# Shorter lead between scores and weighted sums in a non-local attention layer, with the order around it rearranged

### What does this kernel compute?

```python
# layer 0, after GroupNorm; s = xf * sigmoid(gate of mean and std)
theta = einsum('oc,ncl->nol', theta_w, s) + theta_b
phi   = einsum('oc,ncl->nol', phi_w, s) + phi_b
g     = einsum('oc,ncl->nol', g_w, s) + g_b
attn  = softmax(einsum('nci,ncj->nij', theta, phi), axis=-1)
nl    = einsum('ncj,nij->nci', g, attn)
x     = x + s + (einsum('oc,ncl->nol', out_w, nl) + out_b)
# layer 1, after GroupNorm
q, k, v = split(w_qkv @ xn);  q = softmax over the 32 channels of a head;  k = softmax over positions
y     = w_out @ (context(k, v) applied to q) + b_out
x     = x + layer_norm_over_channels(y) * g
```

### Which lines change?

It does these things together.

- The lead of the scores over the weighing falls from 17 steps to 14, with the constants of all later stages. The DMAs of one cell now write all 128 partitions of 8 key tiles (runs of 1 KB) where they wrote 32 partitions of 32 tiles (runs of 4 KB); g's tiles take the matching order, and ScalarE waits for two cells per two quads in place of eight cells per unit.
- Theta's stores move ahead of the cell's sends and are bunched; the projections between the steps are ordered anew, and g is turned as soon as two chunks are copied, at steps 12 to 18.
- Exponentials and transposes of the last row's four cells come in every second step. The last 12 low parts are made on VectorE in place of GpSimd, and the last output product is split in two halves with its own x tile.
- Each of the 15 steps without scores holds four small float32 matmuls whose result nobody reads. The 16 such matmuls at the end of the layer become 7.
- The second layer's weights are loaded ahead of x1, rounded on ScalarE inside the first layer, and w_out is centred two chunks later.

```diff
@@ -94,20 +94,28 @@
     R1, R2, R3, STEPS = 4, 7, 9, 11
     RING = 8
     SLOTS = 5
-    LEAD = 17
-    EXP_LAG, FLIP_LAG, HIGH_LAG = 4, 5, 15
-    SUMS_AT, INV_AT, WEIGH_AT = 13, 22, 26
-    NL_AT, OUT_AT, RES_AT, AFFINE_AT = 35, 40, 42, 37
-    STORE_AT, FETCH_AT = 39, 43
-    TURN_AT = 13
+    LEAD = 14
+    EXP_LAG, FLIP_LAG, HIGH_LAG = 4, 5, 12
+    SUMS_AT, INV_AT, WEIGH_AT = 13, 20, 23
+    NL_AT, OUT_AT, RES_AT, AFFINE_AT = 32, 37, 39, 34
+    STORE_AT, FETCH_AT, FETCH_LAST_AT = 36, 40, 114
+    LAST_AFFINE_AT, LAST_SUMS_AT = 126, 136
+    HALF_HIGH_AT, HALF_LOW_AT, HALF_OUT_AT = 136, 137, 141
 
     BEFORE = (("phi", 0), ("theta", 0), ("phi", 1), ("phi", 2))
     BETWEEN = ((("phi", 3), ("phi", 4)), (("phi", 5), ("phi", 6)), (("phi", 7), ("theta", 1)),
-               (("g", 0),), (("g", 1),), (("theta", 2),), (("theta", 3), ("g", 2)),
-               (("g", 3), ("theta", 4)), (("theta", 5),), (("theta", 6), ("g", 4)), (("theta", 7),),
-               (("g", 5), ("g", 6)), (("g", 7),))
+               (("g", 0), ("g", 1)), (("theta", 2), ("theta", 3)), (("theta", 4), ("theta", 5)),
+               (("theta", 6), ("g", 2)), (("g", 3),), (("theta", 7),), (("g", 4),), (("g", 5),), (("g", 6),),
+               (("g", 7),))
+
+    TURNS = (12, 13, 14, 14, 15, 16, 17, 18)
+
+    STORES = {1: (2, 3), 2: (4, 5), 3: (6,), 5: (7,)}
+
+    IDLING = 4
     EARLY_LOW = 5
     KEPT = 6
+    DVE_LOW_FROM = CELLS - 12
     STAGED = 5
...
@@ -218,6 +232,12 @@
         slot = 2 * u % self.SLOTS
         return self.pT[:, slot:slot + 2, :, at, :].rearrange("p t a ... -> p (t a) ...")
 
+    def low_done(self, m):
+
+        if m < self.DVE_LOW_FROM:
+            return self.pl_ready, m + 1
+        return self.pl_late, m - self.DVE_LOW_FROM + 1
+
     def cell(self, n):
         return self.cells[:, n % self.RING, :]
 
...
@@ -237,6 +257,17 @@
             return self.th[:, b, 0, :], self.th[:, b, 1, :]
         return self.th_out[:, (b - 2) % self.STAGED, 0, :], self.th_out[:, (b - 2) % self.STAGED, 1, :]
 
+    def behind(self, s, lag):
+
+        last = CELLS - ROW_CELLS
+        if s - lag < last:
+            return [s - lag] if s >= lag else []
+        c, odd = divmod(s - lag - last, 2)
+        return [last + c] if not odd and c < ROW_CELLS else []
+
+    def turns(self, s):
+        return [i for i in range(NCK) if self.TURNS[i] == s]
+
     def between(self, s):
         return self.BETWEEN[s] if 0 <= s < len(self.BETWEEN) else ()
...
@@ -269,9 +300,10 @@
             if c == 0 and r >= self.SLOTS:
                 sp.wait_ge(self.pv_done, (r - self.SLOTS) // 2 + 1)
             sp.wait_ge(self.flipped, n + 1)
+            tiles = slice(c * CELL // P, (c + 1) * CELL // P)
             for a in range(P // QB):
-                sp.dma_start(self.pT[c * QB:(c + 1) * QB, r % self.SLOTS, a, :, :].bitcast(F32),
-                             self.cells[a * QB:(a + 1) * QB, n % self.RING, :].rearrange("p (k q) -> p k q", q=QB)
+                sp.dma_start(self.pT[:, r % self.SLOTS, a, tiles, :].bitcast(F32).rearrange("p k q -> p (k q)"),
+                             self.cells[a * QB:(a + 1) * QB, n % self.RING, :].rearrange("i (d x) -> i d x", d=P // QB)
                              ).then_inc(self.cell_sent[n % self.RING], 16)
 
         def fetch_theta(b):
@@ -285,16 +317,14 @@
             sp.dma_start(x1_d[b], self.xr[:]).then_inc(sh.x1_stored, 16)
 
         def fetch_x(b):
-            if 0 < b <= self.KEPT:
+            if b > 0:
                 sp.wait_ge(sh.x1_stored, 16 * b)
-            elif b > self.KEPT:
-                sp.wait_ge(self.res_done, KT * b)
             sp.dma_start(self.xr[:], x_v[:, :, tokens(b)]).then_inc(self.xr_loaded, 16)
 
         for n in range(CELLS):
+            for b in self.STORES.get(n, ()):
...
@@ -305,13 +335,21 @@
             b, at = divmod(n - self.FETCH_AT, BLOCK)
             if at == 0 and 0 <= b < self.KEPT:
                 fetch_x(b + 1)
+            if n == self.FETCH_LAST_AT:
+                sp.wait_ge(sh.scored, (NCK - 1) * BLOCK)
+                sp.dma_start(self.x_last[:], x_v[:, :, tokens(NCK - 1)]).then_inc(self.x_last_loaded, 16)
+        def load_x1(b):
+            sp.dma_start(xs[:, :, tokens(b)], x1_d[b]).then_inc(sh.x1_loaded if b < 4 else sh.x1_first, 16)
+
         for n in range(CELLS - self.RING, CELLS):
             sp.wait_ge(*self.sent(n))
-        sp.wait_ge(sh.scored, CELLS).then_inc(sh.ring_free, 1)
+        sp.wait_ge(sh.scored, CELLS)
+        load_weights()
         sp.wait_ge(sh.x1_stored, 16 * self.KEPT)
-        for b in range(self.KEPT):
-            sp.dma_start(xs[:, :, tokens(b)], x1_d[b]).then_inc(sh.x1_loaded, 16)
-        fetch_x(NCK - 1)
+        load_x1(4)
+        load_x1(5)
+        for b in range(4):
+            load_x1(b)
 
...
@@ -363,12 +401,11 @@
                 ins = pool.tensor_tensor(p, p.bitcast(F32), high.bitcast(F32), ALU.subtract)
             ins.then_inc(self.pl_ready, 1)
 
-        for m in range(CELLS):
+        for m in range(self.DVE_LOW_FROM):
             prob_low(m)
             b, at = divmod(m - (self.NL_AT - self.LEAD), BLOCK)
             if at == 0 and 0 <= b < NCK - 1:
                 out_low(b)
-        out_low(NCK - 1)
 
 
...
@@ -426,13 +463,13 @@
 
         def turn_g(i):
             if i == 0:
-                pe.wait_ge(self.g_copied, NCK)
                 pe.wait_ge(self.thl_ready, NCK)
+            pe.wait_ge(self.g_copied, i // 2 * 2 + 2)
             if i >= 2:
                 pe.wait_ge(self.gTl_ready, i - 1)
             for j in range(QUAD):
                 ins = pe.transpose(psM[:, i % 2, j * P:(j + 1) * P],
-                                   self.g_f[:, i * QUAD + j, :, :].rearrange("p c q -> p (c q)"), sh.ident[:])
+                                   self.g_f[:, i * QUAD + j, :], sh.ident[:])
             ins.then_inc(self.g_turned, 1)
 
         def scores(n):
...
@@ -471,7 +510,7 @@
 
         def weigh_low(m):
             u, j = divmod(m, UNIT_QUADS)
-            pe.wait_ge(self.pl_ready, m + 1)
+            pe.wait_ge(*self.low_done(m))
             for i in range(QUAD):
                 kt = j * QUAD + i
                 ins = pe.matmul(psO[:, u % 2, 0:UNIT], self.gT_h[:, kt, :], self.turned(u, kt),
...
@@ -502,6 +541,22 @@
                 three_pass(psM[:, k, :], self.wout_h[:, w], self.wout_l[:, w],
                            self.nl_h[:].rearrange("p t q -> p (t q)"), self.nl_l[:].rearrange("p t q -> p (t q)"),
                            True, True, low=(self.nll_ready, b + 1)).then_inc(self.out_mm, 1)
+
+        def output_half(h):
+            pe.wait_ge(self.nlh_ready, NCK + h)
+            if h == 0:
+                pe.wait_ge(self.rb_ready, UNITS)
+                pe.wait_ge(self.res_done, KT * (NCK - 1))
+            half = slice(h * UNIT, (h + 1) * UNIT)
+            for k in range(KT):
+                w = slice(k * P, (k + 1) * P)
+                pe.matmul(psM[:, k, half], self.wout_h[:, w], self.nl_h[:, h, :], start=True, stop=False)
+                pe.matmul(psM[:, k, half], self.wout_l[:, w], self.nl_h[:, h, :], start=False, stop=False)
+            pe.wait_ge(self.nll_ready, NCK + h)
+            for k in range(KT):
+                w = slice(k * P, (k + 1) * P)
+                pe.matmul(psM[:, k, half], self.wout_h[:, w], self.nl_l[:, h, :],
+                          start=False, stop=True).then_inc(self.out_mm, 1)
 
         pe.wait_ge(sh.consts, N_CONSTS)
         pe.wait_ge(self.x_piece[NCK - 1], 16)
...
@@ -519,12 +574,16 @@
         for s in range(CELLS + self.LEAD + 1):
             if s < CELLS:
                 scores(s)
+            if s == CELLS:
+                pe.wait_ge(self.evaced, CELLS - 1)
             for what, c in self.between(s):
                 projection(what, c)
-            if self.TURN_AT <= s < self.TURN_AT + NCK:
-                turn_g(s - self.TURN_AT)
+            for i in self.turns(s):
+                turn_g(i)
             if 0 <= s - self.LEAD < CELLS:
                 weigh_high(s - self.LEAD)
+            if s >= CELLS:
+                keep_clock(pe, psA[:, 1, 0:P], sh.grp[:], sh.ident[:], self.IDLING)
             if 0 <= s - self.LEAD - 1 < CELLS:
                 weigh_low(s - self.LEAD - 1)
             u, at = divmod(s - self.INV_AT, UNIT_CELLS)
@@ -533,11 +592,13 @@
             b, at = divmod(s - self.OUT_AT, BLOCK)
             if at == 0 and 0 <= b < NCK - 1:
                 output(b)
-        output(NCK - 1)
-        keep_clock(pe, psO[:, 0, 0:P], sh.grp[:], sh.ident[:], 16)
-
-
-    def act(self, act):
+            if s == self.HALF_OUT_AT:
+                output_half(0)
+        output_half(1)
+        keep_clock(pe, psO[:, 0, 0:P], sh.grp[:], sh.ident[:], 7)
+
+
+    def act(self, act, weights_high):
         sh = self.sh
...
@@ -562,8 +623,9 @@
 
         def g_copy(c):
             act.wait_ge(self.g_mm, c + 1)
-            js = slice((c % 2) * (CK // QB), (c % 2 + 1) * (CK // QB))
```

(156 more changed lines are left out.)

### What does the profiler show before the change?

How to read it: one execution, slowest core, us unless ns; L and a number is a source line. 1 busy time by engine, 2 the same in 40 slices (tenths; PEclk the granted TensorE clock), 3 DMA queues, 4 the chain that set the end, 5 groups by cost and what they waited for, 6 DMA issues and landing times.

```text
span 584.0 us, 9328 instructions; the slowest of 8 cores (580.6 to 584.0 us)
## 1 busy us (share of the span) xinstructions
PE 539.8 (92%) x3284; PEld 476.2 (82%) x3284; DVE 444.2 (76%) x712; ACT 396.2 (68%) x615; POOL 372.0 (64%) x206
## 2 busy tenths in 40 slices
PE   0699998999999999999999999999977799999994
PEld 0677877999999889989989998998966588988973
DVE  3656879989889789979889988988921085577668
ACT  3434658878977877887887787787873526556544
POOL 5440006788988978889897897898898832234110
PEclk9999999999999999999999999999998899999998
DMA  8301788999879998998998998898896400000003
GB/s 216 108 2 36 226 258 172 216 217 207 197 183 228 206 215 216 216 209 214 219 211 211 224 202 208 218 217 172 216 207 174 158 0 1 1 1 1 1 1 144
DMA packets 36207, 92.39 MB, mean 158 GB/s; under 512 B 9152, under 2 KB 10816, under 8 KB 36160
## 3 DMA queue, kind: packets, MB, share of 16 engines
q1 hardware_dynamic: 36160, 91.79, 66.6%
HBM read 16.26 MB, written 8.39 MB: 42 GB/s over the span
## 4 chain that ended last, share of the span: by engine, by line
PE 79%; DVE 6%; POOL 4%; DMA 3%; ACT 2%; SPq 2%; issue 2%; DVEq 0%; ACTq 0%
PE psA L379 10%; PE psA L383 9%; PE psA L380 9%; PE psO L466 9%; PE psO L468 9%; PE psO L477 9%; PE l_ps L1067 5%; POOL pT L363 4%; PE l_ps L1057 3%; PE l_ps L1110 2%; DMA cells<-in_x 2%; PE l_ps L1134 1%; DVE cells L783 1%; SPq L273 1%; PE l_ps L1091 1%
## 5 line engine op out<-in xcount | busy, mean ns | idle before, releaser
L363 POOL TENSOR_TENSOR pT<-pT,ph 128x1024 fp32r<-128x1024 f32 x104 | 249.1, 2407 | 95.5 <-ACT ph L600 94.8
L773 DVE TENSOR_SCALAR_CACHE_REDUCE cells<-psA 128x1024 f32<-128x1024 f32 x128 | 154.6, 1208 | 34.3 <-PE psA L383 21.0
L783 DVE STREAM_TRANSPOSE cells<-cells 128x1024 f32<-128x1024 f32 x128 | 158.1, 1235 | 3.7 <-ACT cells L548 3.7
L600 ACT ACTIVATE ph<-pT 128x1024 fp32r<-128x1024 f32 x104 | 110.0, 1058 | 64.6 <-PE psO L468 49.4
L548 ACT ACTIVATE cells<-cells,nm 128x1024 f32<-128x1024 f32 x128 | 145.8, 1139 | 5.0 <-DVE nm L778 5.0
L466 PE MATMUL psO<-ph,gT_h 128*128 128x256 f32 x512 | 129.0, 285 | 4.0 <-ACT ph L600 4.0
L468 PE MATMUL psO<-ph,gT_l 128*128 128x256 f32 x512 | 127.8, 283 | 0.0
L379 PE MATMUL psA<-phi_h,th 128*128 128x512 f32 x256 | 103.5, 404 | 3.4 <-DVE cells L773 2.5
L466 PEld LDWEIGHTS psO<-ph,gT_h 128*128 128x128 f32 x512 | 97.5, 190 | 10.8 <-ACT ph L600 6.4
L468 PEld LDWEIGHTS psO<-ph,gT_l 128*128 128x128 f32 x512 | 97.4, 190 | 4.6
L383 PE MATMUL psA<-phi_l,th 128*128 128x512 f32 x256 | 100.6, 393 | 0.0
(11 more groups left out here) (185 smaller groups left out, 763.8 us busy)
## 6 DMA issues: line engine op xcount, KB each, us to landing
pT<-cells SPq DMA_DIRECT2D x512, 128.0 KB, 3.4
cells<-in_x SPq DMA_DIRECT2D x8, 512.0 KB, 10.9
xr<-in_x SPq DMA_DIRECT2D x8, 512.0 KB, 6.1
th_d<-th_out SPq DMA_DIRECT2D x6, 512.0 KB, 3.6
th<-th_d SPq DMA_DIRECT2D x6, 512.0 KB, 6.4
x_d<-xr SPq DMA_DIRECT2D x6, 512.0 KB, 3.5
l_xs<-x_d SPq DMA_DIRECT2D x6, 512.0 KB, 9.4
out_y<-l_xs SPq DMA_DIRECT2D x3, 512.0 KB, 2.8
```

The costliest lines, as they stand in the source:

```text
L363: ins = pool.tensor_tensor(p, p.bitcast(F32), high.bitcast(F32), ALU.subtract)
L600: ins = act.activation(self.ph[:, m % 2, :, :].rearrange("p k (a q) -> p a k q", q=QB), self.turned(u, at).bitcast(F32), ACT.Copy)
L773: ts_(self.cell(n), self.score_tile(n), 1.0, None, ALU.mult, ALU.max, accum_out=self.mx[:, r % 2, c:c + 1]).then_inc(self.evaced, 1)
L783: dve.transpose(self.cell(n), self.cell(n)).then_inc(self.flipped, 1)
```

### How long did it take before?

| what | value |
|---|---|
| time before, median of 3 runs | 584.33 us (584.23 to 584.62) |
| the profiled execution's own time | 585.7 us |
| span of its slowest core, core 1 | 584.0 us |
| TensorE matmul busy | 539.8 us (92%) |
| VectorE busy | 444.2 us (76%) |
| ScalarE busy | 396.2 us (68%) |
| GpSimd busy | 372.0 us (64%) |
| TensorE's share of the chain of work that ended last | 79% |
| mean granted TensorE clock, core 1 | 0.987 |

### What happened to the run time?

New time over old: 1.0016, so close to no change.

The kernel after takes 586.11 us (median of 20 runs) against 585.16 us for the kernel before (20 runs beside them). The ratio is 1.0016, with a 95% interval of 1.0008 to 1.0023. Whatever the kernel, some executions run at a lower granted clock on some of the cores and take longer; ratios are taken from executions without that.

What follows compares the result with a forecast made beforehand. TensorE was taken to bound the kernel until the last scores near 420 us, GpSimd's low parts the 18 steps behind. Terms -3.5 + 4.3 - 6.5 - 4 - 3 = -12.7 us gave 571.6 us; predicted 571.5, between 563 and 584 us.

Steps and rivals of the forecast that it cites:

- The steady steps: nothing but three more steps of weighing: Steps with scores: the shorter lead puts three more weighing steps of 1.44 us beside scores, adding 4.3 us.
- The start gives 3.5 us: Between 60 and 100 us: TensorE's 3.45 us idle, where g's turning waits for a theta store, goes; 3.5 us off.
- The tail gives 6.5 us: Steps behind the last scores: 42 us becomes 15 steps of 2.44 us, 36 us; 6 to 7 us off.
- the idling matmuls eat most of what GpSimd gives back: Tail: four idling matmuls of about 0.25 us cost 1.0 us a step, beside 1.44 us of weighing.
- The handover to the second layer gives 4 us: 461.7 to 471.9 us: half the last output done earlier, seven idling matmuls replace 16; about 4 us off.
- The second layer's start gives 3 us, part of it from the clock: Second layer's start: w_out leaves VectorE's path, clock stays above 0.83 of 460 to 480 us; 3 us off.
- The rival: DMA runs of 1 KB instead of 4 KB slow the queue: DMA queue: packets 20% longer, 128 steps grow from 2.8 to about 3.0 us, near 597 us; slower had 0.13.

### Why was the prediction wrong?

**The main cause of the outcome is a wait that the prediction did not look for.** The change moves the inverse of the sums two steps earlier (22 to 20) and the output product three (40 to 37). The product must wait until ScalarE has copied the turned inverse out of the same PSUM bank, and that copy sits in ScalarE's order behind a rounding of 1.06 us that waits for TensorE's weighing of the same step. Before, a whole step of 2.83 us lay between; after, none does. TensorE idles about 1 us (0.98 to 1.08) ahead of each of the six output products in the steady steps, the step of the product takes 5.53 us instead of 4.22, and a block of 16 steps 48.3 us instead of 47.1. With the copy moved ahead of the rounding in ScalarE's loop, and nothing else, the changed kernel took 577.43 us, 0.9872 (0.9854 to 0.989) of the time before, instead of 1.0016. The other way round, the kernel before with only its output product one step earlier was slower, 1.0175 (1.0138 to 1.0211). So the cause is shown by taking it out and by putting it in.

The steps of the prediction, one by one:

- **The steady steps: nothing but three more steps of weighing.** This step failed. The sum had 4.3 us for the three steps and took the rest of the body as unchanged, without a reason: it compares none of the distances between stages that the constants set. The steady stretch, from VectorE's reading of score cell 28 to that of cell 127, grew from 290.0 to 298.5 us; with the copy moved ahead of the rounding it was 291.1.
- **The start gives 3.5 us, the whole idle time that was put down to a wait for a theta store.** Mis-sized. From cell 0 to cell 28 the kernel grew by 3.1 us, where 4.3 less 3.5 was forecast, so that some 1 us was gained. The 3.5 us came from core 1, which idled longest there: 3.45 us against 2.36 in the mean of the eight cores. The wait for the store did go, but TensorE still idles 2.96 us there, on core 1 and in the mean of the cores, now until VectorE has made g's low part. Rows of ScalarE and VectorE in that place, kernel after, core 1, and the turning that waits for them:

```profile
81.41 1.17 ACT L627 ACTIVATE g_f<-psO,bias 128x512 f32<-128x512 f32 x1
82.38 0.63 ACT L645 ACTIVATE gT_h<-psM 128x512 fp32r<-128x512 f32 x1
...
83.04 0.69 DVE L837 TENSOR_TENSOR gT_l<-psM,gT_h 128x512 fp32r<-128x512 f32 x1 [1.33 <-ACT gT_h L645]
83.65 1.23 DVE L863 STREAM_TRANSPOSE cells<-cells 128x1024 f32<-128x1024 f32 x1
...
84.81 1.18 DVE L853 TENSOR_SCALAR_CACHE_REDUCE cells<-psA 128x1024 f32<-128x1024 f32 x1
...
86.00 0.68 DVE L837 TENSOR_TENSOR gT_l<-psM,gT_h 128x512 fp32r<-128x512 f32 x1
...
86.83 0.63 PE L471 MATMUL psM<-ident,g_f 128*128 128x128 f32 x4 [1.77 <-DVE gT_l L837]
```

  From 83.04 us VectorE runs without a gap: transpose, reading of the scores and low part are some 3 us a step, where TensorE's steps 12 and 13 need only 1.8 to 3.1. Ahead of that it had idled 1.33 us for ScalarE, whose copy of g takes 1.17 us here and 0.69 in the kernel before. With theta's stores alone moved ahead of the sends, the kernel before kept 1.08 us of the 2.36 (means of the cores) and took 584.64 us, 0.9991 (0.9976 to 1.0006) of its time, so the store was the larger part of that wait and still gave nothing that can be told. Why the changed kernel idles longer there than with the stores alone moved, by the doubled turning of step 14, by ScalarE's slower copy or by another part of the new order, was not tried.
- **The tail gives 6.5 us, and the idling matmuls eat most of what GpSimd gives back.** The price of a step was nearly right: it is 0.95 us of high passes, 0.89 us for the four idling matmuls (0.22 each, 0.25 forecast) and 0.48 us of low passes, 2.33 us where 2.44 was forecast. The 0.25 took the clock of 0.83, a mean over 20 us, for that of the sixteen idling matmuls, which was 0.75 in their own stretch and gives 0.22. The sum of the steps slipped: 15 of 2.44 us are 36.6 us, 5.4 less than the 42 us that it put for the tail before, and not 6 to 7. The stretch was 4.7 us shorter, 5.5 without the output's wait. What the idling matmuls eat was wrong for this kernel: with them left out it took 587.55 us, 1.0048 of the time before, no faster than with them. TensorE then idles in the tail for the last cells' DMAs and for the late copy, the next weights come too late behind it, and the granted clock was 0.83 and 0.50 in stretches of the tail and of the handover.
- **The handover to the second layer gives 4 us.** It gave 4.4.
- **The second layer's start gives 3 us, part of it from the clock.** It gave 1.9. The low clock of 0.83 from 460 to 480 us was a mean. In finer stretches it was 0.55 from 465 to 470 us and 1.00 from 470 us on, so it lay wholly in the handover, and what remained for the second layer was the 1.37 us that TensorE waited for the first exponential and little more.
- **The rival: DMA runs of 1 KB instead of 4 KB slow the queue.** This did not happen. The share of the engines' time that the queue took fell from 90.0% to 76.0% (79.3% with the copy moved ahead), and the sends landed in 2.7 us instead of 3.4.

Together: -12.7 us was forecast. Without the output's wait, the mean of the cores' spans fell by 7.4 us, from 582.5 to 575.1 us; the missing 5 us are mostly the start and the steady steps (3.6), the second layer (1.1) and the tail (1.0). The wait then took 8.2 us, more than what was left.

### What carries over to other kernels?

When a pipeline's lead is shortened, write down each pair of stages that are tied by a semaphore and the steps between them, before and after: a pair that loses its one step of slack puts its wait into every block, and here about 1 us of idle time ahead of each output product cost 8.2 us in all and outweighed the 7.4 us that the rest had gained. A small copy that frees a PSUM bank belongs ahead of the large operation that itself waits for the engine which needs the bank. And an idle stretch read on one core is not the mean of the cores: the 3.45 us in the start were 2.36 in the mean, and with their main cause removed alone the tail of the slowest cores grew and the total did not move.

### What did the runs show of the hardware?

- The same kind of wait costs more once it is longer. In the changed kernel the granted clock stayed at 1.00 after idle stretches of 0.98 us and the block lost 1.2 us. In the kernel before with its inverse turned one step later the idle stretches were 2.49 us; after most of them the clock fell to 0.50 for about 3 us, and such a block lost 4.1 us. The Trainium skill, "TensorE: Matmul & The Clock Gate", section "What's actually happening", says that the clock of an idling array is gated to 1.2 GHz and that of a busy one runs at 2.4 GHz. By that, the trace agrees, with matmuls of 512 columns 0.43 us apart at 0.50 and 0.23 us at 1.00.
- The length of one idle stretch alone did not settle whether the clock fell. In the run with the late inverse one of six stretches of 2.5 us on core 5 was followed by a clock of 1.00, the other five by 0.50. In the start of the changed kernel a stretch of 2.15 us on core 0 was followed by 0.50 and one of 2.32 us on core 5 by 1.00. What decides it is not shown here.
- ScalarE's copy of g out of PSUM took 1.17 to 1.19 us with the new order of its output elements, against 0.69 us before, for the same 128 by 512 elements.
- DMAs from SBUF to SBUF of 128 KB in runs of 1 KB, spread over all partitions, took less of the engines' time than in runs of 4 KB into 32 partitions, 11% less by the MB. Which of the two, size or spread, does it was not tried.
